# Eight visits' sums at a time in the last part, products carried out by ScalarE, blocks turned in pairs, and reordered dense layers

**Profile.** One profiled execution on the slowest core, in us unless ns is written; L12 is line 12 of the kernel. 1 busy time (PEld: TensorE's weight loads), 2 busy tenths in 40 slices (PEclk: granted clock), 3 DMA queues, 4 the chain that ended last, 5 costly groups with the idle time before them and its releaser, 6 DMA issues.

```text
span 689.3 us, 12044 instructions
## 1 busy us (share of the span) xinstructions
PE 649.5 (94%) x5052; PEld 330.9 (48%) x5052; DVE 453.2 (66%) x407; ACT 71.3 (10%) x156; POOL 303.0 (44%) x324
## 2 busy tenths in 40 slices
PE   0499999998999999998999999999999999999997
PEld 0266676666566666766433333333333333334342
DVE  0257778785677777785777888788888888860000
ACT  1111100101111001002111100100000000001111
POOL 6777777524776667746777777500000000000000
PEclk9999999999999999999999999999999999999999
DMA  5133444332434333443322222211111111300000
GB/s 145 45 85 109 118 124 121 107 98 81 116 103 119 105 114 113 115 115 79 102 66 66 81 70 73 71 39 57 39 52 45 50 48 38 126 1 0 1 0 0
DMA packets 29094, 52.31 MB, mean 76 GB/s; under 512 B 8529, under 2 KB 8657, under 8 KB 28914
## 3 DMA queue, kind: packets, MB, share of 16 engines
q1 hardware_dynamic: 18802, 41.04, 19.0%
q0 software_dynamic: 10240, 10.51, 7.1%
HBM read 51.51 MB, written 0.00 MB: 75 GB/s over the span
## 4 chain that ended last, share of the span: by engine, by line
PE 90%; POOL 4%; issue 2%; ACT 1%; DVE 1%; DMA 1%; DVEq 0%
PE prod L272 49%; PE zsum L297 27%; PE prod L325 10%; POOL raw L236 4%; PE turned L251 4%; PE prod L279 1%; DVE y L413 1%; DMA idx<-ids 0%; ACT y L390 0%; DMA raw<-tbl,idx 0%; ACT emb L362 0%; ACT diag L353 0%; ACT y L394 0%; DVEq L405 0%
## 5 line engine op out<-in xcount | busy, mean ns | idle before, releaser
L413 DVE TENSOR_TENSOR y<-prod,emb 128x1024 f32<-128x1024 f32 (+1 forms) x392 | 441.1, 1185 | 153.0 <-PE prod L272 152.9
L272 PE MATMUL prod<-emb,kw 64*128 64x256 f32 (+1 forms) x2280 | 364.2, 463 | 0.3
L236 POOL DMA_INDIRECT raw<-tbl,idx x320 | 302.8, 946 | 139.4 <-issue 93.6
L272 PEld LDWEIGHTS prod<-emb,kw 64*128 64x128 f32 x2280 | 213.5, 189 | 133.2 <-DVE y L413 62.5
L297 PE MATMUL zsum<-y,cst 128*32 128x256 f32 (+1 forms) x2340 | 192.9, 454 | 2.7 <-DVE y L413 2.7
L297 PEld LDWEIGHTS zsum<-y,cst 128*32 128x32 f32 x2340 | 69.8, 109 | 112.2 <-issue 44.9
L353 ACT COPY diag<-turned 64x256 f32<-64x256 f32 (+1 forms) x60 | 26.3, 438 | 374.3 <-PE turned L251 374.2
L251 PE MATMUL turned<-cst,raw 128*128 128x128 f32 x160 | 31.8, 303 | 31.3 <-DMA raw<-tbl,idx 26.1
L325 PE MATMUL prod<-z,raw 128*128 128x512 f32 x112 | 48.6, 594 | 0.0
L251 PEld LDWEIGHTS turned<-cst,raw 128*128 128x128 f32 x160 | 17.0, 145 | 60.8 <-issue 43.3
L325 PEld LDWEIGHTS prod<-z,raw 128*128 128x128 f32 x112 | 21.1, 190 | 27.5 <-issue 27.5
(11 more groups left out here) (3 smaller groups left out, 0.3 us busy)
## 6 DMA issues: line engine op xcount, KB each, us to landing
kw<-kstream SPq DMA_DIRECT2D x117, 320.0 KB
raw<-tbl,idx POOLq DMA_INDIRECT x320, 2.4
raw<-w SPq DMA_DIRECT2D x1, 1792.0 KB, 8.5
w_sb<-w SPq DMA_DIRECT2D x1, 512.0 KB, 5.9
idx<-ids SPq DMA_DIRECT2D x1, 160.0 KB, 2.8
cst<-consts SPq DMA_DIRECT2D x1, 95.0 KB, 2.8
z<-dense_t SPq DMA_DIRECT2D x1, 64.0 KB, 5.1
w_sb<-w SPq DMA_DIRECT2D x1, 1.0 KB, 5.7
```

What stands on the lines that cost most here:

```text
L236: pool.indirect_dma_start(raw[:, slot, i, EMBED * f:EMBED * (f + 1)], None, tables[field], bass.IndirectOffsetOnAxis(ap=idx[:, t, field:fi ...
L272: last = pe.matmul(acc[:, f, to], w[rows, :], emb_of[rows, kept(h, n), cols], start=True, stop=True, tile_position=(EMBED * f, 0))
L413: dve.tensor_tensor(y[:, v % Y_RING, :, used].rearrange("p f (k c) -> p f k c", k=two), prod[v % PRODS][:, :, used].rearrange("p f (k c) - ...
```

**Timings so far.**

| What | Value |
|---|---|
| Time, median of 3 | 692.54 us (692.05 to 692.56) |
| The profiled execution | 691.13 us, its span 689.3 us |
| TensorE matmul busy | 649.5 us (94%) |
| VectorE busy | 453.2 us (66%) |
| ScalarE busy | 71.3 us (10%) |
| GpSimd busy | 303.0 us (44%) |
| 330 to 617 us (the last part): TensorE, VectorE, ScalarE busy | 285.5, 229.9, 23.3 us of 287 |
| 600 to 690 us: TensorE busy | 82.5 us of 90 |
| Mean granted TensorE clock | 0.995 of full speed |

**Task.**

```python
e = jnp.stack([tbl_0[ids[:, 0]], ..., tbl_39[ids[:, 39]]], axis=1)      # (1024, 40, 64)
p, q = e[:, row], e[:, col]                # row, col: the 780 pairs of fields, i < j
z = jnp.einsum('bpk,epk,bpe->bp', p, kernel, q)                        # kernel (64, 780, 64)
h = jnp.concatenate([z, dense_ctx], axis=1)                            # (1024, 796)
h = jnp.maximum(h @ W_top1 + b_top1, 0.0)                              # 512
h = jnp.maximum(h @ W_top2 + b_top2, 0.0)                              # 256
y = h @ W_top3                                                         # (1024, 1)
```

**Modification.** In the last part a batch has eight visits and its sums come five visits after its last product (in the other parts four and three, as before); `y` has 15 slots. Of the visits of the last part, the first to fifth after the one before which sums stand are first copied by ScalarE from PSUM to one of four SBUF slots `taken`; VectorE reads them there, and TensorE waits for that copy instead of VectorE before it uses the product buffer again. In the first two parts, from block 10 on, two blocks are turned together into the two halves of `turned`. In the dense layers the seventh group of `z`, with 12 of its rows in use, and the 16 dense inputs go to a 32-row tile `z_rest`, held four times by 16 small transfers for each half, so that four matmuls on 32-row tiles stand in for one full row group; the third layer uses four column tiles of 128 samples each; the halves are interleaved layer by layer; the last batch of sums comes after the first column group of the first layer; and the output leaves in four transfers.

```diff
--- before.py
+++ after.py
...
+FULL = 6
...
-K_RING, RAW_RING, Y_RING, PRODS, DIAG_RING = 4, 8, 8, 3, 3
+K_RING, RAW_RING, Y_RING, PRODS, DIAG_RING = 4, 8, 15, 3, 3
 KEPT = 26
-BATCHED = 4
+OUT_RING = 4
+BATCHED = {256: 4, 512: 8}
 PARTS = [(0, 256), (256, 256), (512, 512)]
-LAG = 3
+LAG = {256: 3, 512: 5}
 LEAD = 2
...
-        shares = max(1, round(len(mine) / BATCHED))
+        shares = max(1, round(len(mine) / BATCHED[width]))
         batches += [mine[len(mine) * i // shares:len(mine) * (i + 1) // shares] for i in range(shares)]
...
-SUMS_DUE = [batch[-1] + LAG for batch in BATCHES]
+SUMS_DUE = [batch[-1] + LAG[PARTS[VISITS[batch[0]][0]][1]] for batch in BATCHES]
+def moved_out(v):
+    return v >= FIRST[2 * BLOCKS] and v - max((d for d in SUMS_DUE if d <= v), default=v) in (1, 2, 3, 4, 5)
+MOVED_OUT = [moved_out(v) for v in range(NVISITS)]
+COUNT = [sum(MOVED_OUT[i] == MOVED_OUT[v] for i in range(v + 1)) for v in range(NVISITS)]
+OUT_VISIT = [v for v in range(NVISITS) if MOVED_OUT[v]]
 def turn_due(b):
@@ -106,11 +119,18 @@
     latest = FIRST[b] - LEAD
     if part and n < 4:
         return [d for d in SUMS_DUE if d <= FIRST[part * BLOCKS] - 2][n - 4]
-    with_sums = [d for d in SUMS_DUE if latest - 8 <= d <= latest]
+    with_sums = [d for d in SUMS_DUE if latest - 10 <= d <= latest]
     return with_sums[-1] if b >= BLOCKS // 2 and with_sums else latest
-TURN = [turn_due(b) for b in range(NPARTS * BLOCKS)]
+TURNS = []
+for b in range(NPARTS * BLOCKS):
+    if PARTS[b // BLOCKS][1] < HALF and b % 2 and b >= 10:
+        TURNS[-1].append(b)
+    else:
+        TURNS.append([b])
+DUE = [turn_due(blocks[0]) for blocks in TURNS]
 def place(part):
@@ -150,25 +170,31 @@
         diag = sb("diag", [P, DIAG_RING, 2, HALF])
         kw = sb("kw", [P, K_RING, CHUNK, P])
         y = sb("y", [P, Y_RING, 2, HALF])
+        taken = sb("taken", [P, OUT_RING, 2, HALF])
         z = sb("z", [P, HALVES, GROUPS, HALF])
-        w1_sb = raw[:, :, :, :].rearrange("p r t c -> p (r t c)")[:, 0:GROUPS * HID1].rearrange(
-            "p (g n) -> p g n", g=GROUPS)
+        z_rest = sb("z_rest", [P, HALVES, HALF])
+        w1_all = raw[:, :, :, :].rearrange("p r t c -> p (r t c)")[:, 0:FULL * HID1 + P]
+        w1_sb = w1_all[:, 0:FULL * HID1].rearrange("p (g n) -> p g n", g=FULL)
+        w1_rest = w1_all[:, FULL * HID1:]
         w2_sb = sb("w2_sb", [P, HID1 // P, HID2])
-        w3_sb = sb("w3_sb", [P, HID2 // P])
+        w3_sb = sb("w3_sb", [P, HID2 // P, 32])
         b1_sb = sb("b1_sb", [P, HID1 // P])
         b2_sb = sb("b2_sb", [P, HID2 // P])
-        h1 = y[:, 0:2, :, :].rearrange("p s f c -> p (s f) c")
-        h2 = y[:, 2, :, :]
-        out_sb = y[0:1, 3, :, :].rearrange("p f c -> p (f c)")
+        h1 = [y[:, 2 * h:2 * h + 2, :, :].rearrange("p s f c -> p (s f) c") for h in range(HALVES)]
+        h2 = [y[:, 2 * HALVES + h, :, :] for h in range(HALVES)]
+        out_sb = y[:, 3 * HALVES, 0, 0:HALVES * P].rearrange("p (h n) -> p h n", h=HALVES)
...
         prod = [ctx.enter_context(nc.psum_tensor(f"prod{i}", [P, 2, HALF], F32)) for i in range(PRODS)]
         zsum = ctx.enter_context(nc.psum_tensor("zsum", [P, HALF], F32))
         turned = ctx.enter_context(nc.psum_tensor("turned", [P, HALF], F32))
+        banks = [turned[:, :]] + [prod[i][:, f, :] for i in range(PRODS) for f in range(2)] + [zsum[:, :]]
...
+        def wait_products_used(eng, v):
+            if MOVED_OUT[v]:
+                eng.wait_ge(out_taken, COUNT[v])
+            else:
+                eng.wait_ge(y_ready, v + 1)
...
-            sp.dma_start(z[DENSE_ROW:P, :, GROUPS - 1, :], dense_t).then_inc(small_in, 16)
+            for m in range(4):
+                sp.dma_start(z_rest[REST * m + 16:REST * (m + 1), :, :], dense_t).then_inc(small_in, 16)
...
             sp.wait_ge(block_turned, NPARTS * BLOCKS)
-            sp.dma_start(w1_sb, w1).then_inc(w1_in, 16)
+            sp.dma_start(w1_all, w1).then_inc(w1_in, 16)
+            for h in range(HALVES):
+                sp.wait_ge(z_saved, (2, 3)[h] * GROUPS)
+                for m in range(4):
+                    for c in range(4):
+                        sp.dma_start(z_rest[REST * m + 4 * c:REST * m + 4 * c + 4, h, :],
+                                     z[32 * c:32 * c + 4, h, FULL, :]).then_inc(rest_in[h], 16)
             sp.wait_ge(h_ready, HALVES * (HID1 // P + HID2 // P + 1))
-            sp.dma_start(out, out_sb).then_inc(out_done, 16)
-            sp.wait_ge(out_done, 16)
+            for c in range(4):
+                sp.dma_start(out.rearrange("o (h c n) -> c o h n", h=HALVES, c=4)[c], out_sb[32 * c:32 * c + 1, :, :]
+                             ).then_inc(out_done, 16)
+            sp.wait_ge(out_done, 16 * 4)
...
-            def turn(b):
-                slot, tiles = b % RAW_RING, len(place(b // BLOCKS)[2])
-                pe.wait_ge(gathered[slot], gathers_into(b))
-                if b:
-                    pe.wait_ge(emb_ready, b)
-                for t in range(tiles):
-                    last = pe.transpose(turned[:, P * t:P * (t + 1)], raw[:, slot, t, :], ident)
-                last.then_inc(block_turned, 1)
+            def turn(blocks):
+                if blocks[0]:
+                    pe.wait_ge(emb_ready, blocks[0])
+                at = 0
+                for b in blocks:
+                    slot = b % RAW_RING
+                    pe.wait_ge(gathered[slot], gathers_into(b))
+                    for t in range(len(place(b // BLOCKS)[2])):
+                        last = pe.transpose(turned[:, at:at + P], raw[:, slot, t, :], ident)
+                        at += P
+                last.then_inc(block_turned, len(blocks))
...
-                    pe.wait_ge(y_ready, v - PRODS + 1)
+                    wait_products_used(pe, v - PRODS)
...
+            while sums < NBATCH - 1:
...
-            pe.wait_ge(small_in, 16 * 5)
+            def first_layer(h, m, **flags):
+                for g in range(FULL):
+                    last = pe.matmul(banks[4 * h + m], w1_sb[:, g, P * m:P * (m + 1)], z[:, h, g, :],
+                                     start=(g == 0 and flags["start"]), stop=(g == FULL - 1 and flags["stop"]))
+                return last
+            def first_layer_rest(h, opened):
+                pe.wait_ge(rest_in[h], 16 * 16)
+                for m in range(4):
+                    rows = slice(REST * m, REST * (m + 1))
+                    last = pe.matmul(banks[4 * h + m], w1_rest[rows, :], z_rest[rows, h, :], start=(m not in opened),
+                                     stop=(m in opened), tile_position=(REST * m, 0))
+                    if m in opened:
+                        last.then_inc(h_acc, 1)
+            def second_layer(h):
+                for m in range(HID2 // P):
+                    acc = HALVES * 4 + 2 * h + m
+                    pe.wait_ge(h_ready, acc - len(banks) + 1)
+                    for k in range(HID1 // P):
+                        last = pe.matmul(banks[acc % len(banks)], w2_sb[:, k, P * m:P * (m + 1)], h1[h][:, k, :],
+                                         start=(k == 0), stop=(k == HID1 // P - 1))
+                    last.then_inc(h_acc, 1)
+            def third_layer(h):
+                acc = HALVES * 6 + h
+                for k in range(HID2 // P):
+                    for c in range(4):
+                        last = pe.matmul(banks[acc % len(banks)][32 * c:32 * c + 32, 0:P], w3_sb[:, k, :],
+                                         h2[h][:, k, P * c:P * (c + 1)], start=(k == 0), stop=(k == HID2 // P - 1),
+                                         tile_position=(0, 32 * c))
+                last.then_inc(h_acc, 1)
+            pe.wait_ge(small_in, 16 * 8)
...
-            banks = [prod[i][:, f, :] for i in range(PRODS) for f in range(2)]
-            accs = 0
-            def layer(w, src, rows, k_tiles, out_rows):
-                nonlocal accs
-                if accs >= len(banks):
-                    pe.wait_ge(h_ready, accs - len(banks) + 1)
-                for k in range(k_tiles):
-                    last = pe.matmul(banks[accs % len(banks)][0:out_rows, :], w[:, k, rows], src[:, k, :],
-                                     start=(k == 0), stop=(k == k_tiles - 1))
-                last.then_inc(h_acc, 1)
-                accs += 1
-            w3_v = w3_sb[:, :].rearrange("p (k o) -> p k o", o=1)
-            for h in range(HALVES):
-                pe.wait_ge(z_saved, (2, 3)[h] * GROUPS)
-                for m in range(HID1 // P):
-                    layer(w1_sb, z[:, h, :, :], slice(P * m, P * (m + 1)), GROUPS, P)
-                pe.wait_ge(h_ready, accs)
-                for m in range(HID2 // P):
-                    layer(w2_sb, h1, slice(P * m, P * (m + 1)), HID1 // P, P)
-                pe.wait_ge(h_ready, accs)
-                layer(w3_v, h2, slice(0, 1), HID2 // P, 1)
+            pe.wait_ge(emb_ready, NPARTS * BLOCKS)
+            pe.wait_ge(z_saved, 2 * GROUPS)
```

(131 more changed lines are left out.)

**Outcome.** Run time went down by 3.5%.

| | Before | After |
|---|---|---|
| Time, median | 692.54 us (692.05 to 692.56) | 668.49 us (667.3 to 668.78) |
| Ratio | | 0.9651, 95% interval 0.9634 to 0.9668 |
| Span of the profiled execution | 689.3 us | 665.5 us |
| First product of 512 columns begins | 336.01 us | 327.03 us |
| TensorE free for the dense layers (before: starts to wait for the last sums) | 614.10 us | 600.28 us |

The four lower rows split the 23.8 us of the two spans: 9.0 us were gained before the last part, 4.8 us in it (278.1 us became 273.3 us), and 10.0 us behind it (75.2 us became 65.2 us).

A forecast was written before the change was run, and what follows sets the result against it. The prediction took TensorE, hardly idle in the last part, as the bound: 692.5 - 8.5 (batches of eight) - 11.5 (dense layers) - 2 (paired turns) = 670.5 us, 8 in 10 between 664 and 678 us.

The forecast's parts named there:

- 11.5, 2 and 8.5 us: Forecast gains: dense layers 11.5 us net, turning pairs of blocks together 2 us, batches of eight in the last part 8.5 us.
- turning fifteen pairs together saves 0.15 us each, 2 us in all.: Turns of blocks: turning fifteen pairs together was to save about 0.15 us each, 2 us in all.
- eight visits would take 10.6 us in place of 10.98: Last part: one batch of eight takes 10.6 us where two of four take 10.98 us; 8.5 us saved in all.
- a wait of 0.2 us: Last part, batch of four: TensorE waits 0.2 us for a product buffer VectorE holds, part of 0.37 us beyond twelve slots.
- the 0.1 to 0.3 us of wait that the forecast left in a run of eight: Last part: ScalarE's copy frees buffers early but isn't faster than TensorE, so 0.1 to 0.3 us of wait stays.
- 7.13 us for 16 matmuls: Basis of the forecast's matmul slot of 0.43 us, from which twelve slots were put at 5.12 us.
- Interleaving was forecast at 3.9 us: Dense layers: interleaving the halves hides three handovers to ScalarE of about 1.3 us each, 3.9 us.
- The wait of 1.44 us ahead of the last sums: Before the dense layers: this 1.44 us wait was to be hidden, counted in the 11.5 us net.
- The first layer saved 4.3 us, not 5.1: Dense layers: twelve slots of the first layer were to go, 5.1 us.
- it saved 1.9 us and not 2.6: Dense layers: the third layer was to shrink from 8 slots to about two, 2.6 us.
- 1.5 us were allowed for transfers and an extra turn together: Dense layers and output: four output transfers and one extra turn were to give back about 1.5 us.
- The way to the other side, a stall of over 1 us in each run of eight: Last part: ScalarE's hop stalls each run, small transfers hold the first layer, time near 696 us; slower had chance 0.03.

**Why the total was right and its terms were not.**

The kernel went from 692.54 to 668.49 us, and 670.5 us were forecast. **The main cause is that TensorE, busy nearly all the time on both sides, was relieved of dead time, and of some work, in three places:** 10.0 us behind the last part (interleaved and smaller dense layers), 9.0 us before it (turned blocks no longer piled up behind one another), 4.8 us within it (half as many changes between products and sums). The forecast had the same three places, but with 11.5, 2 and 8.5 us. That its total was close was luck: it had 7 us too few in one place and 5.2 us too many in the other two.

**The step that failed most: "turning fifteen pairs together saves 0.15 us each, 2 us in all."** The price of a shared turn is right: a turn of two tiles holds TensorE for 0.37 us and one of four for 0.59 us. What was missed is where the turns stood. The rule for their place gave block 19 a later visit (93) than block 20 (89), and block 39 a later one (199) than block 40 (195). Blocks are turned in order, so 19, 20 and 21, and again 39, 40 and 41, were turned in a row, through the one PSUM tile that ScalarE must empty each time. The kernel before shows it in its timeline (start us, duration us, engine, line, operation; in brackets the idle time before it and what ended it):

```profile
160.70 0.44 PE L251 MATMUL turned<-cst,raw 128*128 128x128 f32 x2
162.08 0.41 PE L251 MATMUL turned<-cst,raw 128*128 128x128 f32 x2 [0.94 <-ACT emb L362]
163.43 0.41 PE L251 MATMUL turned<-cst,raw 128*128 128x128 f32 x2 [0.95 <-ACT emb L362]
...
312.20 0.44 PE L251 MATMUL turned<-cst,raw 128*128 128x128 f32 x2
313.58 0.63 PE L251 MATMUL turned<-cst,raw 128*128 128x128 f32 x4 [0.94 <-ACT emb L362]
315.58 0.98 PE L251 MATMUL turned<-cst,raw 128*128 128x128 f32 x4 [1.37 <-ACT emb L362]
316.49 4.57 PE L272 MATMUL prod<-emb,kw 64*128 64x256 f32 x28
320.99 1.92 PE L297 MATMUL zsum<-y,cst 128*32 128x256 f32 x28
```

From 160.70 to 163.78 us TensorE does three turns worth 1.11 us, and from 312.20 to 316.49 us three worth 1.55 us. A pair takes its first block's place, so block 19 went with 18 and block 39 with 38, and the piles dissolved; so did a double turn near 190 us. These waits were in the list of TensorE's waits before (5.2 us for ScalarE's copies, five times) and weren't put into the sum. A second cost was on no list: the clock. Behind the second pile the granted clock was 0.50, that is 1.2 GHz, from 316 to 319 us (in the row: the stretch, its length, busy us and count of TensorE, weight loads, VectorE, ScalarE and GpSimd, the granted clock, the share of the DMA engines and GB/s):

```profile
316.00:319.00 3.00, 3.00 (x15) 2.24 (x15) 0.38 (x1) 1.17 (x2) 2.25 (x3) 0.50 0.12 27
```

The 28 products behind the pile took 4.50 us (316.49 to 320.99 us); after the change the same number took 3.52 us at the full clock:

```profile
308.49 3.60 PE L319 MATMUL prod<-emb,kw 64*128 64x256 f32 x28
312.01 1.92 PE L344 MATMUL zsum<-y,cst 128*32 128x256 f32 x28
```

By the two traces 8.9 of the 9.0 us are thus 2.2 us from fifteen shared turns, 4.7 us from the two piles (0.3 us of it the third turn at the lower clock), 1.0 us from the double turn and 1.0 us from the clock behind the second pile. That the pile brought the clock down isn't shown: with every block turned by itself the same pile stands in the trace, and the clock stays full behind it. Two edits test the piles. With every block turned by itself the changed kernel took 677.12 us; with every block by itself and only blocks 19 and 39 moved one batch of sums earlier it took 671.15 us. By these medians 6.0 us belong to two misplaced turns, and 2.7 us to the shared turns and the double turn. In the traces of the two the piles account for 4.1 us. Two of the four executions with every block by itself took 2.5 us longer than the traced one, at a lower mean clock (0.992 against 0.997); they weren't traced, so what they add to the 6.0 us stays open.

**The last part: right in mechanism, too large by its start.** The forecast said that eight visits would take 10.6 us in place of 10.98; they take 10.64. It said that eights need ScalarE's copies; without them a batch takes 11.61 us and the kernel 688.67 us, because with three product buffers TensorE falls back to VectorE's 1.13 us a visit. But it put the 0.37 us that a batch of four has over its twelve matmul slots (a slot is the 0.43 us from one weight load to the next) down to two changes between row-tiled and column-tiled matmuls and a wait of 0.2 us. That wait costs nothing: with batches of four, two of four visits copied by ScalarE and sums five visits late, the gap between the loads is gone and a batch still takes 5.49 us. What is left beside the slots is as much in a batch of four (5.49 us less twelve slots, 0.33 us) as in one of eight (10.64 us less 24 slots, 0.32 us): it comes once a batch, with the pair of changes of tiling. So the 0.1 to 0.3 us of wait that the forecast left in a run of eight doesn't show either, and the gain of eights is one pair less in eight visits: 24 x 0.34 = 8.2 us. Two figures of this sum don't follow from what they are said to rest on: 7.13 us for 16 matmuls divide to 0.446 us, and it is the weight loads that stand 0.43 us apart; and 24 times the step from 10.98 to 10.6 us is 9.1 us, not 8.5. The Trainium skill, page TensorEngine Tiling (Array Packing), section Key Properties, says that a change of the tiling mode drains TensorE; the trace agrees, with weight loads 0.95 us apart across the change in place of 0.43 us.

What the sum left out is the start of the part. With sums half as frequent, the same rule puts blocks 44 and 45 at one visit, and the part's first sums come only after twelve visits, of which the last four aren't copied:

```profile
329.94 0.66 PE L297 MATMUL turned<-cst,raw 128*128 128x128 f32 x4
331.88 0.66 PE L297 MATMUL turned<-cst,raw 128*128 128x128 f32 x4 [1.28 <-ACT emb L441]
332.46 3.70 PE L319 MATMUL prod<-emb,kw 64*128 64x512 f32 x16
...
342.50 1.13 PE L319 MATMUL prod<-emb,kw 64*128 64x512 f32 x4 [1.68 <-DVE y L511]
```

The double turn takes 2.52 us where two single ones take 1.18, and TensorE then waits 1.68 us for VectorE: 3.0 us of the 8.2 are given back, 5.2 remain, and 4.8 were measured. With batches of four and no copies the changed kernel took 673.39 us, 4.9 us more, and its last part 278.0 us in place of 273.3 us. That these two events are the whole remainder is read from the trace; they weren't removed by themselves.

**The dense layers: 10.0 us against 11.5.** Interleaving was forecast at 3.9 us, and with the halves one after the other the kernel took 3.9 us more. The wait of 1.44 us ahead of the last sums is gone. The first layer saved 4.3 us, not 5.1: 20.7 to 21.0 us and 1.07 us a half, 43.8 us in place of 112 slots or 48.1 us, since the four small matmuls and the changes of tiling around them take 1.07 us and not two slots. The third layer takes 1.5 us, not 3.4, so it saved 1.9 us and not 2.6. By the trace the output cost more: from the issue of its transfers to the end of the span took 1.61 us before (687.69 to 689.3) and 3.86 us after (661.64 to 665.5), because four transfers are issued over 2.44 us. That is 2.25 us given back, where 1.5 us were allowed for transfers and an extra turn together, and more than the 1.9 us that the third layer saved; no run tried the third layer and its output by themselves. These parts add to about 9.3 us; 0.7 us aren't assigned. The 16 small transfers for the second half cost nothing: they were issued from 608.20 to 618.08 us, and TensorE needed them at 624.19 us.

**The way to the other side, a stall of over 1 us in each run of eight, didn't come.** A copy took 1.03 us on average, against about 1.0 us forecast, and the five followed each other every 0.91 us. That this path exists was seen elsewhere: with batches of four, sums three visits late, and the last two visits of each batch copied, each batch took 6.49 us and the kernel 720.54 us.

**What to carry to other kernels.**

When a tile is filled and emptied in turn by two engines, look for places where several fillings stand in a row: three turns in a row took 4.29 us for 1.55 us of work, and moving two of forty early turns was worth 6.0 us by the medians, 4.1 us of them as waits in the traces. Look at the granted clock behind such a place too. Put the same kind of tiled matmul together, but count what must be held meanwhile: batches of eight were worth about 5 us with the products copied out and cost 15 us against batches of four without it. A relief engine adds a hop; put it on work whose result isn't wanted next, and don't take a short gap between weight loads for lost time until its removal has shortened the run.

**What the runs showed of the hardware that was not expected.**

- VectorE's multiply of 1,024 float32 columns takes 1,220 ns with both inputs in SBUF and 1,218 ns with one in PSUM. The Trainium skill, page VectorE: DVE Perf Modes, section The TRN2 errata, gives a smaller fixed cost for SBUF (58 cycles) than for PSUM (120 cycles); for this operation, with its other input in SBUF in both cases, no difference is seen, and the measurement decides. For ScalarE the same table has 172 cycles and one per element at 1.2 GHz from PSUM, an estimate of 997 ns for the copy; measured were 1,017 to 1,033 ns by run, and copies in a row began every 0.91 us, so their records overlap.
- A late weight load can be free: with and without a gap of 0.2 us ahead of the last product's loads, four products took 3.64 us.
- Small transfers on one queue were issued about every 0.6 us: the four of the output over 2.44 us, the sixteen for the second half over 9.88 us. From the first issue of the output to the end of the span took 3.86 us with four transfers and 1.61 us with one.
- The granted clock was 0.50 for some 3 us behind three turns with two waits of 0.94 and 1.37 us between them, and stayed full behind the same three turns in another run, with waits of 0.85 and 1.28 us.
